# Constant weight addresses for the 128-row tiles of a mixture-of-experts kernel

**Profile.** How to read it: one execution, slowest core, us unless ns; L and a number is a source line. 1 busy time by engine, 2 the same in 40 slices (tenths; PEclk the granted TensorE clock), 3 DMA queues, 4 the chain that set the end, 5 groups by cost and what they waited for, 6 DMA issues and landing times.

```text
span 568.9 us, 15893 instructions
## 1 busy us (share of the span) xinstructions
PE 524.5 (92%) x4554; PEld 447.6 (79%) x4555; DVE 378.2 (66%) x1249; ACT 275.0 (48%) x631; POOL 272.8 (48%) x216
## 2 busy tenths in 40 slices
PE   8986899878949999999999999999999999999992
PEld 6664776657728889988888888888888888888782
DVE  3468899999999676768755645555556456464542
ACT  3458677687636636422524425334335344253431
POOL 5766787788846534773423323324224223233222
PEclk9989778998879999999999999999999999999997
DMA  5864564586544324556543433423423424324321
GB/s 173 308 208 153 166 214 169 207 305 208 170 131 127 41 38 73 94 109 142 122 66 39 59 54 39 69 40 46 66 37 46 65 37 50 52 28 58 47 32 20
DMA packets 79183, 58.42 MB, mean 103 GB/s; under 512 B 51937, under 2 KB 72290, under 8 KB 79010
## 3 DMA queue, kind: packets, MB, share of 16 engines
q1 hardware_dynamic: 64434, 38.91, 26.1%
q0 software_dynamic: 14320, 18.89, 19.3%
q10 hardware_dynamic: 384, 0.06, 0.1%
HBM read 23.97 MB, written 24.55 MB: 85 GB/s over the span
## 4 chain that ended last, share of the span: by engine, by line
PE 69%; DVE 12%; POOL 7%; issue 4%; ACT 4%; DMA 3%; POOLq 0%; ACTq 0%; SPq 0%; DVEq 0%
PE banks L876 33%; PE banks L892 30%; POOL w_low L598 3%; PE banks L770 2%; ACT hT L984 2%; DVE stats L1227 2%; DVE w_low L1312 2%; DVE statsT L1263 2%; DMA out<-nb,token 2%; POOL rsT L593 2%; POOL queues L587 1%; POOL rs L578 1%; PE banks L781 1%; DMA w_high<-subject_ids 1%; PE banks L792 1%
## 5 line engine op out<-in xcount | busy, mean ns | idle before, releaser
L629 POOL DMA_INDIRECT out<-nb,token x71 | 115.8, 1631 | 219.7 <-ACT nb L1099 190.5
L876 PE MATMUL banks<-rT,w_high 128*128 128x256 f16 (+1 forms) x1248 | 196.4, 265 | 7.2 <-DMA rT<-queues 6.6
L892 PE MATMUL banks<-w_high,stage 128*128 x1136 | 188.2, 273 | 0.9
L876 PE MATMUL banks<-rT,w_low 128*128 128x256 f16 (+1 forms) x624 | 163.3, 264 | 0.0
L892 PE MATMUL banks<-w_low,stage 128*128 x568 | 154.8, 273 | 0.0
L1083 ACT ACTIVATE xb<-banks,feat 128x256 f32<-128x256 f32 (+1 forms) x312 | 120.2, 454 | 49.7 <-PE banks L876 42.8
L876 PEld LDWEIGHTS banks<-rT,w_high 128*128 x1248 | 114.6, 98 | 24.8 <-issue 8.2
L892 PEld LDWEIGHTS banks<-w_high,stage 128*128 128x128 f16 x1136 | 110.5, 98 | 14.7 <-issue 2.0
L1099 ACT ACTIVATE nb<-act,gate 128x256 f32<-128x256 f32 x71 | 32.6, 501 | 180.4 <-DVE act L1569 175.5
L1544 DVE TENSOR_TENSOR stage<-xb,stage 128x512 f16<-128x512 f32 (+1 forms) x156 | 100.5, 644 | 5.4
L1542 DVE CAST stage<-xb 128x512 f16<-128x512 f32 (+1 forms) x156 | 66.1, 424 | 53.9 <-ACT xb L1083 52.7
(11 more groups left out here) (193 smaller groups left out, 540.4 us busy)
## 6 DMA issues: line engine op xcount, KB each, us to landing
stage<-expert_w SPq DMA_DIRECT2D x32, 512.0 KB, 5.4
xb<-x SPq DMA_DIRECT2D x8, 512.0 KB, 4.2
out<-rb SPq DMA_DIRECT2D x8, 512.0 KB, 3.3
queues<-pad_row SPq DMA_DIRECT2D x9, 260.0 KB
out<-nb,token POOLq DMA_INDIRECT x71, 4.0
queues<-h_rows,slot POOLq DMA_INDIRECT x64
b<-exp_b SPq DMA_DIRECT2D x1, 1024.0 KB, 6.8
rT<-queues SPq DMA_TRANSPOSE x39, 3.8
```

Of the source, the lines that this page charges most:

```text
L629: nc.gpsimd.indirect_dma_start(out=out, out_offset=bass.IndirectOffsetOnAxis(ap=token[:, i.par, s:s + 1], axis=0), in_=yg[:, i.par, s, :], ...
L876: last = nc.tensor.matmul(ps_in(i, c), w[:, at], features(i)[:, v, k, :], start=(n == 0), stop=(n == 3 * DC - 1))
L892: last = nc.tensor.matmul(ps_out(i.par)[:, s, :], v[:, i.par, c, s * P:(s + 1) * P], w[:, at], start=(n == 0), stop=(n == 3 * FC - 1))
```

**Starting point.**

| what | value |
|---|---|
| measured time, median (lowest to highest) of 3 | 570.22 us (569.06 to 572.87) |
| profiled execution: its own time, its span | 570.78 us, 568.9 us |
| busy share of the span: PE, PEld, DVE, ACT, POOL | 92%, 79%, 66%, 48%, 48% |
| chain that ended last, by engine | PE 69%, DVE 12%, POOL 7%, issue 4%, ACT 4%, DMA 3% |
| output add, POOL's DMA: issue to landing, median | 4.0 us |
| feature load, SP's DMA transpose: issue to landing, median | 3.8 us |
| DMA bytes, mean rate over the span | 58.42 MB, 103 GB/s |

**Task.**

```python
# D = 256, EXPERTS E = 8, FF = 1024, TOPK = 2, N = 4096 tokens
probs = softmax(h_flat @ router_w)
gates, idx = top_k(probs, TOPK)
gates = gates / gates.sum(-1, keepdims=True)
combine = zeros((N, E)).at[arange(N)[:, None], idx].add(gates)
hid  = relu(einsum('nd,edf->nef', h_flat, exp_w1) + exp_b1)
eout = einsum('nef,efd->ned', hid, exp_w2) + exp_b2
y = einsum('ned,ne->nd', eout, combine)
return x + y.reshape(x.shape)
```

**Change tried.** For a 128-row tile, SP copies the expert's first-layer weights, high and low part (512 KB each), from their run-time address in SBUF to one of two fixed places in SBUF, which alternate by tile. TensorE waits for the copies and takes the weights from there. The places lie in buffers of earlier stages (`rb`, `h_rows`); ahead of the first copy SP waits until `rb` has been stored. Tiles of 256 rows are as before.

```diff
--- before.py
+++ after.py
@@ -389,6 +389,9 @@
         yb = act_all[:].rearrange("p (s d) -> p s d", d=D)
         yg = nb[:].rearrange("p (a s) d -> p a s d", a=2)
         b2_loaded = sem("b2_loaded")
+        half_weights = [flat[:, 0:2 * DC * FF].rearrange("p (v n) -> p v n", v=2) for flat in (
+            rb[:].rearrange("p a t d -> p (a t d)").bitcast(F16), h_rows[:].rearrange("p a t o -> p (a t o)"))]
+        half_loaded = [sem("half_loaded0"), sem("half_loaded1")]
         features_loaded = [sem("features_loaded0"), sem("features_loaded1")]
         fields_loaded = [sem("fields_loaded0"), sem("fields_loaded1")]
         in_done, hid_ready, split_high, split_low, out_done, y_ready = (
@@ -501,6 +504,10 @@
                     sp.dma_start_transpose(features(i).rearrange("p v k s -> p (v k) s"),
                                            queues[bass.ds(row, i.rows), 0:D].bitcast(F16)
                                            ).then_inc(features_loaded[i.par], 16)
+                    if i.sub < SUB:
+                        of_expert = bass.ds(expert_of(sp, i) * (DC * FF), DC * FF)
+                        for v, w in enumerate((w_high, w_low)):
+                            sp.dma_start(half_weights[i.par][:, v], w[:, of_expert]).then_inc(half_loaded[i.par], 16)
                     wait(sp, meta_taken, i.g - 1)
                     sp.dma_start(fields[:, i.par, 0:i.sub].bitcast(U32),
                                  queues[bass.ds(row, i.rows), D:ROW // 2].rearrange("(s p) d -> p s d", p=P)
@@ -533,6 +540,8 @@
                 with sp.Fori(EARLY // 2, WHOLE // 2) as h:
                     load(Tile(h, 0))
                     load(Tile(h, 1))
+                for par in range(2):
+                    sp.wait_ge(x1_stored[par], GROUPS // 2 * 16)
                 with sp.Fori(WHOLE // 2, TILES // 2) as h:
                     load(half_tile(h, 0))
                     load(half_tile(h, 1))
@@ -864,6 +873,8 @@
                 def layer_in(i):
                     e = expert(i, load=True)
                     pe.wait_ge(features_loaded[i.par], (i.half + 1) * 16)
+                    if i.sub < SUB:
+                        pe.wait_ge(half_loaded[i.par], (i.half - WHOLE // 2 + 1) * 32)
                     for c in range(FC):
                         if c % 2 == 0:
                             wait(pe, hid_ready, (i.g - 1) * PAIRS + c // 2 + 1)
@@ -871,9 +882,14 @@
                             pe.wait_ge(centred_ready, GROUPS * GT)
                         n = 0
                         for k in range(DC):
-                            at = bass.ds(e * (DC * FF) + (k * FF + c * P), P)
-                            for w, v in ((w_high, 0), (w_high, 1), (w_low, 0)):
-                                last = nc.tensor.matmul(ps_in(i, c), w[:, at], features(i)[:, v, k, :],
+                            if i.sub < SUB:
+                                at = slice(k * FF + c * P, k * FF + (c + 1) * P)
+                                high, low = half_weights[i.par][:, 0, at], half_weights[i.par][:, 1, at]
+                            else:
+                                at = bass.ds(e * (DC * FF) + (k * FF + c * P), P)
+                                high, low = w_high[:, at], w_low[:, at]
+                            for w, v in ((high, 0), (high, 1), (low, 0)):
+                                last = nc.tensor.matmul(ps_in(i, c), w, features(i)[:, v, k, :],
                                                         start=(n == 0), stop=(n == 3 * DC - 1))
                                 n += 1
                         if c % 2 == 1:
```

**Estimate beforehand.** TensorE's chain of first and second layers was taken to bound the seven last 128-row tiles, then serial output adds. Saving 5 us gives at best 565 us; a third given back makes 566.5 us likeliest, range 563.0 to 574.0.

**Outcome.** New time over old: 0.9925, so faster.

The changed kernel takes 0.9925 of the time of the kernel before (95% interval 0.9904 to 0.9945): the medians of 20 executions each are 568.11 us and 571.67 us, and the ratio is worth 4.3 us (3.1 to 5.5). The ratio is taken over fast executions alone and is not the quotient of these two medians (0.9938, or 3.6 us). On the 570.22 us that were shown before, the ratio gives 565.9 us.

What follows compares the result with a forecast made beforehand.

Steps and rivals of the forecast that it cites:

- 5 us gained on TensorE: First layers of the first six 128-row tiles: four save about 1.2 us each, the first two 0.1 to 0.15 each.
- short waits for copies: TensorE in the 128-row tiles: copies just about fit, so short waits; with slower adds they give back a third of the gain.
- somewhat slower output adds: Output adds of the last tiles: somewhat slower beside the copies; with TensorE's short waits they give back a third of the gain.
- the address arithmetic: TensorE's first-layer weight loads: 16 x 78 ns = 1.25 us a tile goes; 48 matmuls should run at about 2.75 us.
- The step on when copies start: SP's queue: a place comes free when the first layer two tiles earlier ends; copies queue behind the tile's feature load.
- the forecast of 7.5 to 9.5 us: Feature issue 1.5 to 2 us plus landing of the copy pair 6 to 7.5 us, against about 8.4 us available.
- The step on what sets the pace behind TensorE: End of the kernel: behind the first layers up to the sixth tile's, the serial output adds set the end.
- The way to the slower side: DMA engines crowded, copies land 13 to 14 us after place is free: about 577 us; slower by over 1% had chance 0.13.

**Why the prediction was right in size and wrong in two of its steps.**

The prediction was 566.5 us: 5 us gained on TensorE, a third of it given back by short waits for copies and somewhat slower output adds (these terms add up to 566.9 us). Measured was 0.9925 of the time before, 565.9 us on the same scale.

**The main cause of the gain is the address arithmetic, as predicted.** TensorE's sequencer computed each of the first layer's 16 run-time addresses a tile in 46 + 32 ns. Without that, 48 matmuls of the first layer take 2.84 us from first start to last end in every 128-row tile, where the kernel before took 2.97 and 3.08 us for the first two and 4.14, 4.09, 4.12 and 3.99 us for the next four: 5.35 us less, against 5 us forecast. That it is the arithmetic and not the place of the weights is shown by a kernel that read them at constant addresses in the full weight arrays (one expert's for all tiles, so the right expert is left out) and copied nothing: also 2.84 us in each tile, and 6.1 us faster than before (ratio 0.9894, 0.9863 to 0.9924). In the changed kernel's chain a pair of weight load and matmul takes 2.68 us / 48 = 56 ns, with run-time addresses 3.98 us / 48 = 83 ns. The Trainium skill ("TensorE: Matmul & The Clock Gate", section Back-to-back issue gap) puts a stream of such pairs with 128 columns at about 81 ns a matmul; here that is the pace with the address arithmetic, not without, and the measurement decides.

**One term of the gain was left out.** While the sequencer was behind, the second layer too started late, 0.11 to 0.14 us after the first layer's last matmul ended; now it starts 0.16 us before that end. That is 0.27 to 0.30 us a tile, 1.7 us for six, so TensorE gained about 7 us and not 5. From the first matmul of these tiles to the end of the fifth one's second layer, which follows the sixth one's first layer, TensorE needed 34.6 us in the kernel that copied nothing, where nothing held it, against 41.75 us before.

**The step on when copies start was wrong.** The prediction let a tile's feature load, and behind it the copies, start when the first layer two tiles earlier ends. They had to wait for SP: its field load for the tile before stood in front, held until VectorE had read older fields, and VectorE was held by an output add. The feature loads went out 1.9, 3.9, 2.0 and 1.2 us after the place was free, for the fourth to seventh 128-row tiles. From there the forecast of 7.5 to 9.5 us was about right or a little long, 7.8, 7.2 and 7.1 us for the fourth to sixth tiles; the time at hand was 7.8 us in the kernel that copied nothing, not 8.4. So TensorE waited 1.84 and 1.11 us, 2.95 us in all, where the prediction had only short waits. The slower adds that it expected are there, and they are part of the lateness: the add that held VectorE first landed in 6.65 us beside the copies, in 3.85 and 3.88 us in the two kernels without copies (before, and with constant addresses), and in 5.38 us in the kernel that copied half of the bytes.

**The step on what sets the pace behind TensorE was missing.** TensorE now needs 5.3 us a tile, but ScalarE and VectorE form a loop from one 128-row tile to the next: ScalarE's relu of the first layer, VectorE's four splits, a load of the expert's number into a register (0.5 us with its arithmetic), the second layer's bias, ScalarE's gate, its own load of the expert's number, the next relu. One round took 6.03 us in the changed kernel (533.70 to 539.73 us), of which ScalarE's register load and its arithmetic were 0.88 + 0.15 us; without copies rounds took 5.90 and 5.45 us, and that load 0.28 + 0.15 us. Before, TensorE took up to 6.9 us a tile and hid the loop.

That this loop is the next bound is shown in two steps. With half of the copied bytes (the low part of the weights is left out) TensorE waited 0.47 us for copies instead of 2.95, and the time stayed (ratio 0.9922, 0.9893 to 0.9951, against 0.9925). When ScalarE and VectorE, besides, no longer loaded the expert's number (one expert's biases serve for all), the steps fell from 6.25 to 5.46 us, the stretch from the first 128-row tile to the end from 57.0 to 53.3 us, 7.8 us less than before (1.6 us of that in the landing of the last but one add, 3.79 against 5.35 us), and up to the fifth tile's second layer the chain ran over TensorE again. These are single traces; by the ratios the second step is worth 1.7 us (0.9893, 0.9846 to 0.9941), and the intervals overlap.

**How the loss divides is not settled.** Of about 7 us on TensorE 4.3 us arrived. The kernel that copied nothing, its loop as before, gained 6.1 us by its ratio, 1.8 us more than the change, with overlapping intervals; up to the issue of the fifth tile's output add its trace gained 4.2 us and that of the changed kernel 2.3 us. So by both measures the copies cost a little under 2 us, and what the loop and the adds ahead of it cost is 1 us by the ratio and about 3 us by the trace. That the number came out near was in part luck: a gain that was forecast too small stood against losses that were forecast too small.

**The way to the slower side did not come about, but its mechanism exists.** Copies alone, with TensorE as slow as before, cost nothing that can be measured (ratio 0.9991, 0.9966 to 1.0017). When each tile got a place of its own for its fields, so that SP issued its feature loads within 0.8 us of a free place, the kernel took 0.9964 of the time before (0.9940 to 0.9989), more than the change. Its trace shows adds of 7.41 and 6.96 us on the chain, the first issued 0.4 us ahead of a copy. The Trainium skill ("Trainium Kernel Development and Optimization", section Key Constraints) says that DMAs issued from SP, ScalarE and GpSimd run on the same 16 DMA engines and interleave; the 7.41 us beside a copy, against 3.58 to 5.35 us in the kernel before, agrees. Halving the copied bytes in that kernel shortened the first of these adds to 6.21 us, left no other over 4.46 us on the chain, and left the ratio at 0.9958, so how much of its loss is contention is open; its run-time field addresses on ScalarE and VectorE were not tried alone.

**Also open:** how much of the copies' waits would come into view with the loop shortened and all bytes copied was not tried.

**What to carry to other kernels.**

When matmuls with few columns run slower than others of their kind, look at the sequencer's register operations in the trace: 78 ns for each run-time address is as much as 1.4 matmuls of 128 columns, and it shows only once the sequencer has used up its lead. Before valuing such a gain, time the loop that the other engines form from tile to tile, register loads included: it was the next bound here, and it takes what it is longer than the new pace of the engine that was made faster. A copy that is off the path can still hold up what lies on it, through the in-order queue that issues it, through a small DMA beside it that others wait for, and through register loads that became longer while it ran.

**What the runs showed of the hardware that was not expected.**

Loading one value from SBUF into a register is not small in such a loop: 0.28 us and 0.15 us of arithmetic on ScalarE, 0.31 + 0.19 us on VectorE for the tile's expert number, and taking both loads away shortened the step by 0.8 us. Nor is it constant. In the 128-row tiles ScalarE's load took 0.28 to 0.29 us in the kernel before and 0.28 to 0.49 us with constant addresses and no copies, but up to 0.88 us in the changed kernel, and 0.81 to 0.87 us in four of seven tiles where the copies ran and nobody read them; that it is the copies that lengthen it is suggested by this and was not tested by itself. Two SBUF to SBUF copies of 512 KB each cost SP 0.51 and 0.54 us to issue, and TensorE started on them 5.1 us after the second one's issue began. An add of 128 rows whose usual landing is 4.0 us took 6.65 us beside such copies in the changed kernel and up to 7.41 us in the one where each tile had a place of its own for its fields.
